# Key tiles of 128 overlapping columns, and stacked key rows six apart, in a cross-attention kernel

## The diff under test

The chunk's four key tiles start at columns 0, 124, 248 and 372 and all take 128 columns as weights, for the scores and for the values; neighbours overlap by four columns. The exponentials and the product with the values use 124, 124, 124 and 128 rows of the results. In `k_stack` and `q_stack` slot s no longer takes 16 contiguous rows but rows s, s+6, s+12 and so on.

```diff
-TK = 125
-NT = CH // TK
+TK = 128
+NT = 4
+K_FROM = [0, 124, 248, 372]
+K_LEN = [124, 124, 124, 128]
...
-                        sp.dma_start(t.k_stack[16 * s:16 * s + 16, (k + 5) % PERIOD, :, :],
+                        sp.dma_start(t.k_stack[s:ROWS:NSLOT, (k + 5) % PERIOD, :, :],
...
-                r = 16 * s + 8 * h2
-                sp.dma_start(t.q_stack[r:r + 8, :, h2, batches, :].rearrange("p g b q -> p g (b q)"),
+                r = 8 * NSLOT * h2
+                sp.dma_start(t.q_stack[r + s:r + 8 * NSLOT:NSLOT, :, h2, batches, :].rearrange("p g b q -> p g (b q)"),
...
-                    a.activation(probs[0:TK, (NT * k + tile) % 3, HALF * half:HALF * (half + 1)],
-                                 s_bank[j % 3][0:TK, 0:HALF], ACT.Exp, scale=SCALE).then_inc(probs_ready, 1)
+                    a.activation(probs[0:K_LEN[tile], (NT * k + tile) % 3, HALF * half:HALF * (half + 1)],
+                                 s_bank[j % 3][0:K_LEN[tile], 0:HALF], ACT.Exp, scale=SCALE).then_inc(probs_ready, 1)
...
-                                      t.k_stack[:, k % PERIOD, g, TK * tile:TK * (tile + 1)],
+                                      t.k_stack[:, k % PERIOD, g, K_FROM[tile]:K_FROM[tile] + TK],
...
-                                  t.v_aug[:, k % PERIOD, tile, vcol:vcol + wd],
-                                  probs[0:TK, (NT * k + tile) % 3, SQ * head:SQ * (head + cnt)],
+                                  t.v_aug[0:K_LEN[tile], k % PERIOD, tile, vcol:vcol + wd],
+                                  probs[0:K_LEN[tile], (NT * k + tile) % 3, SQ * head:SQ * (head + cnt)],
...
-                    m = pe.matmul(bank_a[0:TK, D * tile:D * (tile + 1)], cT[:, kk % 3, TK * tile:TK * (tile + 1)],
+                    m = pe.matmul(bank_a[0:TK, D * tile:D * (tile + 1)], cT[:, kk % 3, K_FROM[tile]:K_FROM[tile] + TK],
```

## The program it belongs to

```python
# x: (32, 56, 128), ctx_1024: (32, 1500, 128), 16 heads of 8
q = relu(layernorm(x) @ Wq + bq); k = relu(ctx @ Wk + bk); v = relu(ctx @ Wv + bv)
scores = einsum('bhqd,bhkd->bhqk', q, k) / sqrt(8)
y = einsum('bhqk,bhkd->bhqd', softmax(scores), v)
x = x + relu(y @ Wo + bo)
x = x + ffn_block(layernorm(x))     # small attention, 8 experts; not touched by the change
```

## Baseline

| | before |
|---|---|
| measured median | 1140.92 us |
| profiled execution, span | 1139.0 us |
| TensorE matmuls busy | 1013.4 us (89%) |
| TensorE weight loads busy | 689.9 us (61%) |
| VectorE busy | 863.6 us (76%) |
| ScalarE busy | 591.0 us (52%) |
| DMA queue, share of 16 engines | 66.9% |

### Its profile

The page is one execution under the profiler, slowest core; times in us unless marked ns, Lnnn a source line. Parts: engine busy times, 40 slices in busy tenths (PEclk is TensorE's granted clock), DMA queues, the critical chain, the costliest instruction groups (busy, mean ns, idle before and its releaser), DMA issues. The chain is left out here.

```text
span 1139.0 us, 31858 instructions
## 1 busy us (share of the span) xinstructions
PE 1013.4 (89%) x11130; PEld 689.9 (61%) x11130; DVE 863.6 (76%) x2029; ACT 591.0 (52%) x1169; POOL 409.8 (36%) x378
## 2 busy tenths in 40 slices
PE   1523899999999999999999999999999999488998
PEld 0311566666666666666666666666666666276665
DVE  7613677777777787778787877777877873888998
ACT  1200565666666656666665656666656566254221
POOL 6311444444444444444444444444444430201000
PEclk9755899999999999999999999999999999798999
DMA  3688787888788888888887788887888870000001
GB/s 79 73 100 102 114 117 114 117 116 114 108 120 113 116 113 113 114 117 114 115 116 108 113 117 114 115 116 109 118 113 116 113 103 5 21 2 1 22 21 32
DMA packets 109582, 107.23 MB, mean 94 GB/s; under 512 B 14281, under 2 KB 108617, under 8 KB 109545
## 3 DMA queue, kind: packets, MB, share of 16 engines
q1 hardware_dynamic: 109544, 106.74, 66.9%
HBM read 28.01 MB, written 0.92 MB: 25 GB/s over the span
## 5 line engine op out<-in xcount | busy, mean ns | idle before, releaser
L443 DVE TENSOR_REDUCE max_part<-m_bank 112x1 f32<-112x500 f32 x768 | 506.8, 674 | 188.3 <-PE m_bank L683 179.1
L373 ACT ACTIVATE probs<-s_bank 125x448 f32<-125x448 f32 x768 | 375.5, 541 | 191.5 <-PE s_bank L666 189.3
L683 PE MATMUL m_bank<-k_stack,q_max 96*112 96x500 bf16 x768 | 307.8, 404 | 39.5 <-DMA k_stack<-kp 21.1
L337 POOL TENSOR_TENSOR kp<-k,kp 128x500 bf16<-128x500 f32 x96 | 109.2, 1137 | 520.5 <-ACT kp L397 440.5
L699 PE MATMUL y_sum<-probs,v_aug 125*25 125x168 f32 (+1 forms) x4608 | 255.3, 296 | 0.2 <-ACT probs L373 0.2
L666 PEld LDWEIGHTS s_bank<-q_turn,k_stack 128*125 128x125 bf16 x3072 | 225.4, 138 | 44.0 <-issue 20.4
L666 PE MATMUL s_bank<-q_turn,k_stack 128*125 128x112 bf16 x3072 | 246.4, 223 | 1.1 <-ACT q_turn L405 0.6
L699 PEld LDWEIGHTS y_sum<-probs,v_aug 125*25 125x25 f32 (+1 forms) x4608 | 136.2, 100 | 104.9 <-issue 65.5
L683 PEld LDWEIGHTS m_bank<-k_stack,q_max 96*112 96x112 bf16 x768 | 100.4, 131 | 125.5 <-issue 57.5
L393 ACT ACTIVATE k<-bank_b,bk 128x500 f32<-128x500 f32 x96 | 65.1, 678 | 204.7 <-PE bank_b L715 204.7
L715 PE MATMUL bank_b<-cT,wk 128*128 128x500 f32 x192 | 101.2, 609 | 28.7 <-DMA cT<-in_ctx 28.7
(11 more groups left out here) (173 smaller groups left out, 809.1 us busy)
## 6 DMA issues: line engine op xcount, KB each, us to landing
k_stack<-kp SPq DMA_DIRECT2D x576, 125.0 KB, 4.6
cT<-in_ctx SPq DMA_DIRECT2D x96, 250.0 KB, 5.0
q_stack<-qp SPq DMA_DIRECT2D x12, 210.0 KB
w<-in_W SPq DMA_DIRECT2D x27, 64.0 KB, 2.0
k_stack<-k_stack SPq DMA_DIRECT2D x5, 250.0 KB, 22.9
out<-x SPq DMA_DIRECT2D x8, 112.0 KB
x<-in_x SPq DMA_DIRECT2D x2, 336.0 KB
x<-in_x SPq DMA_DIRECT2D x2, 112.0 KB
```

The lines of the kernel that those rows point to most:

```text
L337: g.tensor_tensor(kp[:, k % 3, 1, :], k32[:, k % 2, :], kp[:, k % 3, 0, :], ALU.subtract)
L373: a.activation(probs[0:TK, (NT * k + tile) % 3, HALF * half:HALF * (half + 1)], s_bank[j % 3][0:TK, 0:HALF], ACT.Exp, scale=SCALE).then_in ...
L443: v.tensor_reduce(max_part[:, kk // CPB % 2, pair, kk % CPB:kk % CPB + 1], m_bank[pair % 2][0:PQ, 0:CH], AX_X, ALU.max).then_inc(max_read, 1)
L683: pe.matmul(m_bank[pair % 2][0:PQ, 0:CH], q_max[:, kk // CPB % 2, PQ * pair:PQ * (pair + 1)], t.k_stack[0:ROWS, kk % PERIOD, pair, :], sta ...
```

## Measured

Faster: a run takes 5.2% less time than it did.

The kernel after takes 1081.82 us (median of 4 runs, 1081.17 to 1082.60) against 1140.62 us before: a ratio of 0.9484, 95% interval 0.9471 to 0.9498, or 59 us less.

What follows compares the result with a forecast made beforehand. The prediction took TensorE to bound the steady part (98% busy), with weight loads pacing the score matmuls. Sum: 1140.9 - 21 (score matmuls) - 2 (transfers) = 1118 us, range 1098 to 1145.

Steps and rivals of the forecast that it cites:

- the mechanism for the score matmuls: Steady part: 128-column bf16 weights likeliest load quickly enough to leave the stream as limit; 8.5 ns times 3072 is 26 us.
- the term for the transfers: Ramp, 60 to 120 us: key rows six apart spread transfers over more partitions, a few per cent faster, some 2 us.
- its point of 102 ns at 25 columns: Weight loads: 102 ns for 25 columns, listed between 84 for 3 and 138 for 125 as growing with columns.
- the slope of 0.44 ns a column: Weight loads: time grows 0.44 ns a column over a fixed part that hides behind the stream.
- 21 of 26 us: Steady part: some of the 26 us returns as waits, VectorE being next in line; 21 us taken as kept.
- The other side: Score weight loads: 128 columns at the same 0.44 ns each, 1.3 ns more per load, ramp unchanged, 1145 us; slower given 0.18.

## Afterwards

### Why the prediction was wrong

The forecast was 1118 us with a range down to 1098; the measured 1081.8 us lies below it. The direction was right, and so was the mechanism for the score matmuls. What failed is the term for the transfers: it was put at 2 us, and the new rows by themselves brought 38.4 us.

**The score matmuls, right.** The forecast said that the weight load sets their pace and that 128 bf16 columns would load quickly enough to leave the 112 moving columns as the limit, 8.5 ns less for each of 3072 matmuls, 26 us in all. Measured: eight of them hold TensorE for 0.39 instead of 0.46 us, 49 ns each instead of 57.5. The load fell from 138 to 100 ns. It is the count that does it: with 127 columns at the same starting places the load took 140 ns, and the kernel 1105.0 us instead of 1081.8. The Trainium skill, "TensorE: Matmul & The Clock Gate", section on weight-path perf modes, says that fast weight load is on when the number of weights is 128 and the type is not FP32. The traces agree: 100 ns for 128 bf16 columns, 140 for 127, and 191 for 128 fp32 columns. One reading of the forecast was off without harm: its point of 102 ns at 25 columns is an fp32 load, and the slope of 0.44 ns a column comes from the two bf16 loads alone (84 ns for 3 columns, 138 for 125).

**How much of it is kept, nearly right, on a condition that was missed.** The forecast kept 21 of 26 us and gave the rest to VectorE. With the transfers already quick, the tiles bring 20.0 us (1101.8 to 1081.8). The length of a step, from one chunk's key matmul to the next, repeats in sixes. One step in six does not get shorter at all (8.57 us): VectorE works through its row-maximum chain there, and the maximum matmul behind it, which waited 0.18 us before, waits 0.49 after. The profile puts this wait of the matmul down to ScalarE, but for the weight load of the same matmul it names VectorE. No run made VectorE quicker, so this rests on the profile of the kernel after:

```profile
446.54 1.86 DVE L445 TENSOR_REDUCE max_part<-m_bank 112x1 f32<-112x500 f32 x3
...
447.26 0.13 PEld L685 LDWEIGHTS m_bank<-k_stack,q_max 96*112 96x112 bf16 x1 [0.65 <-DVE max_part L445]
447.26 0.42 PE L685 MATMUL m_bank<-k_stack,q_max 96*112 96x500 bf16 x1 [0.49 <-ACT probs L375]
```

But with the rows left contiguous the same tiles gave only 11.8 us (1128.3 us): at a DMA share of 0.84 the stacked keys came late in two steps of six. The forecast expected the transfers to stay nearly as slow as they were, and then its 21 us would have been about 12. That the number stood is luck: the other half of the change removed a wait that the forecast did not have.

**The transfers, wrong, and the main cause of the outcome.** The forecast took the transfers to run a few per cent faster, worth some 2 us, and only in the ramp (the time before the first score matmul). The rows six apart by themselves brought 38.4 us (1101.8 us), two thirds of the whole. In the profiled executions 34.1 us of it lay in the ramp, as the first score matmul started at 89.4 instead of 123.5 us, and 5.3 us behind it. The same packets kept the DMA engines 37.1% of the span busy instead of 66.9%, and the key transfers landed 2.4 us after issue instead of 4.6. The profile of the kernel before said where the weight lay: from 60 to 120 us DMA was 86% busy and TensorE used a third of its time. The time of that stretch followed the transfers, so "a few per cent" was the number that had to be earned from the trace, and it was only assumed.

**What in the ramp was slow.** The forecast spoke of the key rows. Most of it was the query rows, each transfer of which put 210 KB into eight neighbouring rows: in single runs, query rows alone six apart took 24.9 us off the ramp, key rows alone 9.0. The context transfers, which TensorE was seen waiting for, suffered with them, though their own addresses were unchanged: the four of the ramp landed after a median of 24.2 us before, 19.8 with the key rows spread, 11.2 with the query rows spread and 6.7 with both. What passes the delay on, the order of their common queue or something else that they share, no run here separates. The Trainium skill, "SBUF — State Buffer", section "Door 1: The DMA port swizzle", says that DMA bandwidth depends on how many of the 16 ports the partitions reach, that four neighbouring partitions share one, and that 32 further on is the same port again. By that rule, as an estimate, 16 neighbouring key rows reach 4 ports and every other row of 32 reaches 8. The runs agree in direction: two apart was as good for the keys as six apart (2.5 and 2.4 us to landing, 4.6 when contiguous). That the ports are the mechanism no trace here shows.

**The other side did not happen.** The strongest way to a slower kernel was that 128 columns load at the old price per column, for 1145 us. That is what 127 columns did, at 140 ns a load: with the rows spread alike, the kernel with 127 took 1105.0 us and the one with 125 took 1101.8.

### What to carry to other kernels

Look at transfers that put many bytes into a few neighbouring rows, even where no wait names them. Here the longest waits named the context and the keys, most of the ramp's gain came from the query transfers, and spreading the same packets over more rows cost nothing but an index. It was worth 38.4 us by itself, where the quicker weight load was worth 11.8 by itself and 20.0 on top of it. Before pricing a change to a transfer, ask what bounds the stretch it acts in: at 86% DMA share and a TensorE busy a third of the time, the transfers were the time. And a bf16 stationary operand just short of 128 columns may be worth rounding up to 128, even by overlapping tiles, where small matmuls are paced by their loads.

### What the runs showed of the hardware that was not expected

- The step at 128 bf16 columns is sharp: 138 ns for 125 columns, 140 for 127, 100 for 128. Above the 84 ns of a load of 3 columns, 127 columns cost 56 ns and 128 cost 16.
- The same number of packets and bytes took 38.0% of the DMA engines' span (1080.2 us) after the change and 66.9% (1139.0 us) before, 6570 against 12190 us of engine time (share times 16 engines times span): 46% less. With the new tiles and the old rows the share was 67.7% (1128.7 us), so the destination rows alone did it.
- In the steady part a DMA share of 0.82 looked like slack, and TensorE's waits for transfers came to well under 1 us from 200 to 800 us. Yet one step in six was 0.26 us longer than with quick transfers; the idle time before the maximum matmuls' weight loads was booked as "issue" (37.4 us in that stretch before, 34.8 with the rows alone).
